# Windowed attention in a fused block: the scores of two units issued together

## The edit

Seven pairs of units (0 and 1, 2 and 3, 7 and 8, 9 and 10, 11 and 12, 13 and 14, 15 and 16) have their scores issued together, in the slot of the first. In each pair the heads of the first unit lie in two row groups and those of the second in the two others, so that four successive matmuls go to four row groups and four banks. The wait in front is now for the exponentials of the unit just before the pair, and one signal stands behind all 24 matmuls. VectorE takes the second unit's maximum right behind the first's, ahead of the other work of that slot. Units 4, 5 and 6 stay alone. In the last pair, as in all of them, the amount of arithmetic is the same.

```diff
+        TOGETHER = (0, 2, 7, 9, 11, 13, 15)
...
             for s, row in enumerate(rows):
                 if 0 <= s - LAG_T < UNITS:
                     mask(s - LAG_T)
-                if s < UNITS:
+                if s < UNITS and s - 1 not in TOGETHER:
                     max_of(s)
+                if s in TOGETHER:
+                    max_of(s + 1)
                 for item in row:
                     if item.kind in TURNS:
                         lo_part(item)
...
             def scores(U):
+                if U - 1 in TOGETHER:
+                    return
+                units = (U, U + 1) if U in TOGETHER else (U,)
                 j, w = UNIT_LIST[U]
 
-                pe.wait_ge(exp_done, CREDIT + U - 1)
+                pe.wait_ge(exp_done, CREDIT + U + len(units) - 2)
...
                 for pair in ((0, 2), (1, 3)):
 
                     for product_no, (x, y) in enumerate(((0, 0), (0, 1), (1, 0))):
-                        for h in pair:
-                            r, g = heads[h]
+                        for unit, h in itertools.product(units, pair):
+                            r, g = heads_of(UNIT_LIST[unit][1])[h]
                             rows = slice(g * HEAD, (g + 1) * HEAD)
                             last = nc.tensor.matmul(
-                                scores_of(U)[0][:, h, :].rearrange("p (s k) -> p s k", s=2), qT[x][rows, r, tokens],
+                                scores_of(unit)[0][:, h, :].rearrange("p (s k) -> p s k", s=2), qT[x][rows, r, tokens],
                                 kT[y][rows, r, :].rearrange("p (s k) -> p s k", s=4)[:, both, :],
                                 start=(product_no == 0), stop=(product_no == 2), tile_position=(g * HEAD, 0))
-                last.then_inc(scores_done, 1)
+                last.then_inc(scores_done, len(units))
```

More of the change, by code:

```diff
@@ L13 @@
 from contextlib import ExitStack
+import itertools
 import numpy as np
@@ L1342, in scores @@
                 both = slice(0, 4, 3) if j == 3 else slice(j % 4, j % 4 + 2)
-                heads, tokens = heads_of(w), queries(j)
+                tokens = queries(j)
                 for pair in ((0, 2), (1, 3)):
                     for product_no, (x, y) in enumerate(((0, 0), (0, 1), (1, 0))):
-                        for h in pair:
-                            r, g = heads[h]
+                        for unit, h in itertools.product(units, pair):
+                            r, g = heads_of(UNIT_LIST[unit][1])[h]
                             rows = slice(g * HEAD, (g + 1) * HEAD)
                             last = nc.tensor.matmul(
-                                scores_of(U)[0][:, h, :].rearrange("p (s k) -> p s k", s=2), qT[x][rows, r, tokens],
+                                scores_of(unit)[0][:, h, :].rearrange("p (s k) -> p s k", s=2), qT[x][rows, r, tokens],
                                 kT[y][rows, r, :].rearrange("p (s k) -> p s k", s=4)[:, both, :],
                                 start=(product_no == 0), stop=(product_no == 2), tile_position=(g * HEAD, 0))
-                last.then_inc(scores_done, 1)
+                last.then_inc(scores_done, len(units))
             def turn_probs(U):
```

## The program it belongs to

```python
x = x + attn(cond(x, cond_1024, w_cond), w_qkv, w_out)
x = x + ffn(recurrence(x, cond_1024, w_x, w_h, b), w1, b1, w2, b2)
# attn: 16 heads of 32 channels, blocks of 128 queries
scores = jnp.einsum('bhnqd,bhnkd->bhnqk', qb, k_kv) * scale   # k_kv: this block's and the previous block's keys
attn = jax.nn.softmax(jnp.where(band_mask, scores, NEG_INF), axis=-1)
ob = jnp.einsum('bhnqk,bhnkd->bhnqd', attn, v_kv)
# recurrence: next_h = tanh(xp_t + prev_h @ Wh), token after token
# ffn: relu(h @ W1 + b1) @ W2 + b2
```

## Baseline

| | |
|---|---|
| median of 3 runs | 387.51 us |
| the profiled execution | 386.8 us |
| its span, slowest core | 385.0 us |
| TensorE matmul busy | 364.2 us (95%) |
| VectorE busy | 247.6 us (64%) |
| ScalarE busy | 179.1 us (47%) |
| GpSimd busy | 45.4 us (12%) |
| mean granted TensorE clock, slowest core | 0.991 |

### One profiled run, no edit

How to read it: one execution, slowest core, us unless ns; L and a number is a source line. 1 busy time by engine, 2 the same in 40 slices (tenths; PEclk the granted TensorE clock), 3 DMA queues, 4 the chain that set the end, 5 groups by cost and what they waited for, 6 DMA issues and landing times.

```text
span 385.0 us, 6988 instructions; the slowest of 8 cores (382.7 to 385.0 us)
## 1 busy us (share of the span) xinstructions
PE 364.2 (95%) x2678; PEld 325.9 (85%) x2678; DVE 247.6 (64%) x734; ACT 179.1 (47%) x552; POOL 45.4 (12%) x56
## 2 busy tenths in 40 slices
PE   1999989999999889999999999999999999999993
PEld 1599868889778679999999999999998888888872
DVE  0676697657778633888888888888788732233222
ACT  1646546343353625656556565656575133222210
POOL 2800083122132600000000000000001400000000
PEclk9999999899999999999999999999999999999998
DMA  6974000000008800940000000000001000000003
GB/s 184 319 161 138 2 2 2 0 2 2 2 1 252 297 0 3 293 145 2 2 0 3 2 0 3 0 2 2 1 2 28 2 1 0 2 0 0 2 2 116
DMA packets 11385, 18.97 MB, mean 49 GB/s; under 512 B 3952, under 2 KB 3952, under 8 KB 10832
## 3 DMA queue, kind: packets, MB, share of 16 engines
q1 hardware_dynamic: 10464, 17.66, 14.9%
q10 hardware_dynamic: 800, 0.53, 0.4%
q0 software_dynamic: 80, 0.26, 0.3%
HBM read 17.40 MB, written 1.05 MB: 48 GB/s over the span
## 4 chain that ended last, share of the span: by engine, by line
PE 88%; DVE 4%; ACT 2%; issue 2%; DMA 2%; ACTq 0%; DVEq 0%
PE ps L1419 25%; PE ps L1213 13%; PE ps L1214 12%; PE ps L1215 12%; PE ps L1424 9%; PE ps L1350 3%; PE ps L1379 2%; DMA x_nat<-xseq 2%; PE ps L1406 2%; ACT probs L736 1%; PE ps L1288 1%; PE ps L1314 1%; PE ps L1360 1%; PE ps L1289 1%; PE ps L1292 1%
## 5 line engine op out<-in xcount | busy, mean ns | idle before, releaser
L1419 PE MATMUL ps<-states,w_h_hi 128*128 128x276 f32 (+1 forms) x560 | 134.3, 337 | 0.0
L1424 PE MATMUL ps<-states,w_h_lo 128*128 128x138 f32 (+1 forms) x526 | 119.0, 226 | 0.0
L1419 PEld LDWEIGHTS ps<-states,w_h_hi 128*128 128x128 f32 x560 | 102.6, 188 | 0.1
L1424 PEld LDWEIGHTS ps<-states,w_h_lo 128*128 128x128 f32 x526 | 100.4, 191 | 0.0
L757 ACT ACTIVATE states<-pre 128x138 fp32r<-128x138 f32 (+1 forms) x140 | 44.8, 320 | 54.7 <-DVE pre L1018 47.4
L1025 DVE TENSOR_TENSOR states<-pre,states 128x138 fp32r<-128x138 f32 (+1 forms) x144 | 42.9, 298 | 13.6 <-ACT pre L760 10.4
L775 ACT ACTIVATE hid_tmp<-ps,b_T 128x512 f32<-128x512 f32 x16 | 18.8, 1178 | 57.4 <-PE ps L1215 57.4
L1012 DVE TENSOR_TENSOR pre<-ps,xp 128x138 f32<-128x138 f32 (+1 forms) x140 | 38.6, 296 | 10.7 <-PE ps L1424 10.6
L760 ACT ACTIVATE pre<-pre 128x138 f32<-128x138 f32 (+1 forms) x140 | 42.4, 303 | 0.0
L1018 DVE TENSOR_TENSOR pre<-pre,ps 128x138 f32<-128x138 f32 (+1 forms) x140 | 40.8, 292 | 1.2
L736 ACT ACTIVATE probs<-ps,neg_max 128x128 f32<-128x128 f32 x68 | 24.1, 367 | 34.3 <-DVE neg_max L951 29.5
(11 more groups left out here) (205 smaller groups left out, 702.9 us busy)
## 6 DMA issues: line engine op xcount, KB each, us to landing
w_raw<-w SPq DMA_DIRECT2D x8, 1024.0 KB, 13.5
stage_probs<-w_cond SPq DMA_DIRECT2D x4, 256.0 KB, 8.2
stage_own<-w_qkv SPq DMA_DIRECT2D x1, 1024.0 KB, 9.9
stage_q<-w_qkv SPq DMA_DIRECT2D x1, 1024.0 KB, 12.6
stage_v<-w_qkv SPq DMA_DIRECT2D x1, 1024.0 KB, 14.6
stage_probs<-w_out SPq DMA_DIRECT2D x8, 128.0 KB, 3.2
stage_own<-w_x SPq DMA_DIRECT2D x1, 1024.0 KB, 8.8
w_h_raw<-w_h SPq DMA_DIRECT2D x1, 1024.0 KB, 8.3
```

The source lines that it names most:

```text
L1419: nc.tensor.matmul(sums[m][:, :, cols], w_h_hi[:, k, m * P:(m + 1) * P], now[:, k, :, cols], start=(taken[m] == 0 and not lo_was_first), s ...
L1424: last = nc.tensor.matmul(sums[m][:, 0, cols], w_h_lo_sb[:, k, m * P:(m + 1) * P], now[:, k, 0, cols], start=False, stop=(taken[m] == DC))
```

## Measured

New time over old: 1.0061, so slower.

| | before | after |
|---|---|---|
| median of 4 executions | 387.38 us | 390.00 us (389.59 to 390.46) |
| ratio to before, 95% interval | | 1.0061 (1.0042 to 1.0081) |
| span of the slowest core | 385.0 us | 388.3 us |
| spans of the eight cores | 382.7 to 385.0 us | 384.7 to 388.3 us |

The change costs 2.6 us.

The account below looks back on a forecast made before the run. TensorE was taken to bound the kernel from about 76 to 123 us. Savings of 4.5 us over five pairs, less stalls of 1.0, 0.6, 1.1, 0.3 and 0.4 us, gave some 1.1 us gained: 386.5 us, range 385.0 to 388.4.

Parts of the forecast that it names:

- A pair costs what one unit cost, 0.91 us: TensorE scores: four row groups start together, a pair costs about 0.91 us, saving 0.9 us per pair, 4.5 us over five.
- The rival that I named: Four weight loads don't overlap: pair saves 0.3 us, 1.5 in all, giving 389.4 us; slower by over 0.2%: chance 0.20.
- The start of units 2 and 3 slips by about 0.4 us: Start of units 2 and 3, now behind the exponentials of unit 1: about 0.4 us lost.
- the sum: Whole kernel: 4.5 - 1.0 - 0.6 - 1.1 - 0.3 - 0.4, some 1.1 us gained.
- Pair 7 and 8 loses 0.3 us: At the pair of units 7 and 8: it may lose 0.3 us.
- 1.0 us for the pair 13 and 14: Short slot ahead of units 13 and 14: TensorE stalls 1.0 us while ScalarE copies transposes and makes four exponentials.
- 0.6 us behind it: Output product behind units 13 and 14: about 0.6 us lost as VectorE's second maximum precedes the remainders TensorE wants.
- 1.1 us behind the pair 15 and 16: Behind units 15 and 16: 1.1 us lost as VectorE's second maximum precedes the remainders TensorE wants.

## Afterwards

### Why the prediction was wrong

386.5 us was predicted, 390.0 us measured, outside the range of 385.0 to 388.4 us and on the other side of the time before, 387.4 us.

**Main cause.** Ahead of units 2 and 3 TensorE now idles 4.61 us instead of 1.1 us: 2.4 us of the 3.5 us more since the pair must wait for the exponentials of unit 1, which come 2.4 us behind those of unit 0, and 1.1 us since the scores of unit 1, paired with those of unit 0, no longer stand in this wait. Behind it TensorE's clock is at 1.2 GHz for a while on all eight cores, and later once more on four of them. With matmuls put into the idle times, all waits kept, no core had a low clock there and the loss was 0.95 us instead of 2.6 us (387.80 and 388.44 us in two executions, against 387.17 us before). So, as far as two executions show, about 1.7 us of the loss is the low clock and about 0.95 us the waits, net of what the pairs gain. With units 2 and 3 alone together, the kernel took 390.62 us; with only the pairs 7 and 8, 9 and 10, 11 and 12, it took 385.25 us in one execution, 1.9 us less than before.

Some figures below are counted from a core's first score matmul to its first matmul of the recurrence, which leaves out that cores start at different times. Before, this way takes 104.7 to 104.8 us on the six cores without a low clock on it; after, 106.4 to 106.7 us on four cores and 109.0 us on four.

**Step by step.**

- *A pair costs what one unit cost, 0.91 us.* Right: 0.92 to 1.01 us at full clock, four matmuls every 0.12 us. The rival that I named, weight loads that don't overlap, isn't what made it slower.
- *The start of units 2 and 3 slips by about 0.4 us.* This is the step that failed: it slipped by 2.4 us. I took the exponentials of unit 1 to follow those of unit 0 at once, 1.5 us. Unit 1's maximum wasn't ready: VectorE stood for 3.38 us in an operation on 128x4 elements that takes 0.17 us elsewhere, until GpSimd's 4.59 us operation ended, and only then could it begin. The same operation stood in the trace before with 3.40 us, and there too unit 1's exponentials ended 2.4 us behind unit 0's, so the slip could have been read. The pair started 2.4 us later, counted from the first score (11.3 us against 8.9 us), and saves 0.9 us of it. As an estimate, the waits of this pair cost 1.4 us at full clock: 105.8 us with all pairs and the idle times filled, less 104.4 us, which is the 105.9 us of one core with units 2 and 3 apart less the 1.5 us of its low stretch.
- *Nothing in the sum for the clock.* The sum treated idle time as its own length. I read the mean clock of 0.991 in the profile before as full speed and didn't ask what a longer gap does. With only the idle time ahead of units 2 and 3 filled, the last of TensorE's waits before the recurrence ends 100.1 to 100.2 us after the first score on the seven cores at full clock up to there. In the changed kernel it ends after 100.5 to 100.9 us on four cores and after 101.7 us on the four slowest, so the low stretch behind units 2 and 3 costs 0.3 to 1.6 us. From there to the recurrence it is 5.8 us at full clock and 7.3 us on the four slowest, so the low stretch at the end of the attention costs 1.5 us. In a kernel with four of the pairs the first one cost a core 3.1 us (106.6 against 103.5 us).
- *The metric is the slowest of eight cores.* With the pairs 0, 7, 9 and 11, six cores were 1.2 us earlier at the recurrence than before, and the kernel was still slower, 389.36 us, since one or two cores fell to the low clock and came 3.1 and 4.7 us later than the six.
- *Pair 7 and 8 loses 0.3 us.* It waited 1.32 us for the exponentials of unit 6. The three pairs 7 and 8, 9 and 10, 11 and 12 together paid off: with them alone the recurrence is reached 1.2 us earlier, less than the 2.7 us that they take off TensorE at 0.9 us each. What the pair 7 and 8 brings by itself no run shows.
- *1.0 us for the pair 13 and 14, 0.6 us behind it, 1.1 us behind the pair 15 and 16.* Near: 0.43 and 0.3 us ahead of the pair 13 and 14, 0.79 us at the product behind it, 1.18 us and 0.56 us behind the pair 15 and 16. But these last waits can bring a low clock as well: on six of eight cores in the kernel with units 2 and 3 apart, 1.5 us more, though on none in the changed kernel. Those two pairs cost more than they bring: by the same estimate 104.4 us against 103.5 us without them.

**What stays open.** Whether the low stretch at the end of the attention, at 142 to 153 us, on four cores of eight after and on one before, comes from the shift in time or from chance isn't shown; the two waits ahead of it (0.88 and 0.78 us) are the same in both kernels, it costs 1.5 us in both, and with the idle time ahead of units 2 and 3 filled it was still there on three cores. That it went away on all cores with these gaps filled is one profiled execution. The split of the waits among the pairs is an estimate, as one of its terms comes from a kernel without a core at full clock.

### What to carry to other kernels

Before two units share one start, look up when the later one's inputs are ready in the trace before: the pair waits for the last of them. And before work is pulled forward on TensorE, look at what it covered where it stood: to take a matmul out of a wait saves nothing there, and the clock may fall behind the idle time that it leaves. Here the pairs among units 7 to 12, whose waits are short (1.3 us at most), paid off as far as these runs show, and the others didn't. And read all cores: a change that brings six cores of eight earlier and two later is a slower kernel, and the mean clock of each core shows it in one line.

### What the runs showed of the hardware

- The granted clock fell behind gaps of quite different length: behind 4.6 us on eight of eight cores, behind 2.2 us on two, two and seven of eight in three kernels with the same code up to there, and behind waits of 1.17 and 0.57 us close together on six of eight in one kernel, one of eight in another and none in the changed one. Behind waits of 0.88 and 0.78 us, the same in every kernel in which they weren't filled, it fell on none to four of eight, and each such stretch cost 1.5 us (7.3 against 5.8 us from there to the recurrence). Filled with matmuls whose results nobody reads, the same gaps had no low stretch on any core.
- The Trainium skill, "TensorE: Matmul & The Clock Gate", Part 1, says that the low clock is the default and that activity lifts it. These traces agree: twelve to thirty-two useless matmuls kept it at 1.00 where it had been 0.79 to 0.86.
- VectorE's operation on 128x4 elements in SBUF took 3.38 us beside GpSimd's of 4.59 us and ended within 0.03 us of it (51.89 and 51.86 us); elsewhere it took 0.17 us. The Trainium skill, "SBUF — State Buffer", the section on SBUF's two separate sides, says that the two engines share a pair of ports, that one instruction holds it to its end and the other blocks. The two ends agree with that, before and after; that it is this port is the page's word, as no run took GpSimd's operation away.
- Twenty-four matmuls with K = 32 in four row groups took 0.92 us, twelve in two row groups 0.91 us.
